# A four-layer recurrent, attention and expert kernel: x loads ahead of the fills, norms ahead of the scatters, the bank released by the copy, all turns set anew

## Chip, core and metric
The kernel runs on one core of one Trainium2 chip. The metric is device microseconds (us) of one execution. Before the change three runs gave 809.56, 801.95 and 811.56 us; the median is 809.56 us.

## What is computed
Eight sequences of 256 tokens of 128 numbers pass through four layers. In outline (shapes as the kernel uses them):

```python
x = hidden_states                                  # 8 x 256 x 128
for layer in range(4):
    xn = (x - mean(x)) * rsqrt(var(x) + 1e-5)      # row norm, per token
    s = attention(xn)    # 0: Mamba-2 with a causal convolution over 4 steps, 1 and 2: gated linear, 3: softmax with rotary
    f = ffn(xn)          # 0 and 2: top 2 of 8 experts + shared experts, 1: ternary weights, 3: gated recurrence
    x = x + silu-like gate of f times s            # 'finish' in the kernel
```

In the first layer's attention the product `xn @ W_in` gives `z`, `xBC` and `dt`. `xBC` goes through `y = b + sum over k of xBC[t-3+k] * w[k]` and silu. The step sizes are `softplus(dt + dt_bias)`. The first layer's experts are chosen by `top_k(xn @ router_w + router_b, 2)`.

## The kernel before
The 2048 tokens are four blocks (`tb`) of 512; a layer and a block make a job. Each of the five engines has a program made of Python generators, one per stream of work: `N` the norms of the first layer, `A` and `B` the front and the back of attention, `D` the decay of the first layer, `R` the routing, `F` the feed-forward parts, `C` the combination of expert answers, `M` and `Y` the softmax attention, and so on. The table `ORDER` holds for each engine a text such as `N3 F3 A1`: the generators' steps are taken in that order, and so the order of each engine's queue is written out by hand. Between engines only semaphores order the work. Each instruction that others need adds one to its engine's semaphore, and a waiting engine holds up all that is queued behind the wait.

TensorE writes to eight banks of PSUM. `take(bank, lane, name)` waits until the step that last released the bank is done. A second table, `WARM`, gives for some of the 824 calls of `take`, by number, how many pairs of dummy matmuls (128x256, bf16, of the tile `ones`) TensorE runs after that wait, ahead of the other waits of the step. Below these are the fill pairs. They compute nothing that is used.

First layer, in the order in which a block's data passes (lines of the kernel before). `sync_program` loads x in four pieces, the constants and weights, and writes zeros from `acc` to two DRAM buffers `sent` (12 transfers, `zero`), which take the tokens sorted by expert. `prep` makes the norm: VectorE `bn_stats` (L1460) and `bn_aggr` (L1469), GpSimd the power -1/2 (L2181, L2185), VectorE `nm` (L1473), ScalarE the scaling into `own` (L1048), TensorE four transposes (L507), ScalarE the copy to `xT` (L1053). One set of `st`, `mv`, `rs` and `nm` serves all blocks. Still in `prep`, TensorE multiplies `xT` with 12 columns (L515), which gives the step sizes and the router's logits, and VectorE adds their biases (L1479, L1480). `route` on VectorE picks two experts per token for two blocks together (L1507 to L1549), TensorE ranks them (L606, L608), and `dispatch` (L1606 to L1674) computes for each token its row in `sent`, which is `place` (L1657). `send` on GpSimd then scatters 16 groups of 128 tokens with indirect DMAs (L2265), and SyncE fetches rows of `sent` for the experts (L2351), which TensorE turns at L883. `attn0_in` is the projection (L548), after which ScalarE reads the bank twice (L1103 copies it to `raw`, L1104 scales it into `xf`), and VectorE runs the convolution (L1747) and the silu (L1756). `attn0_decay` on GpSimd makes `lw` (L2202) for the TensorE products of L575.

Of the kernel before, what the change touches and what calls it, by code (L numbers as in the profile page):

```python
# [8 lines left out]
ALU = mybir.AluOpType  # L9
# [15 lines left out]
def counts(text):  # L25
# [22 lines left out]
    "scalar": steps(  # L48
# [12 lines left out]
    "vector": steps(  # L61
# [18 lines left out]
    "pool": steps(  # L80
# [4 lines left out]
    "sync": steps(  # L85
# [5 lines left out]
}  # L91
WARM = dict(counts(
# [56 lines left out]
def width(n):  # L149
    return slice(128 * n, 128 * n + 128)  # L150
# [103 lines left out]
def program(nc, d, out):  # L254
    ctx = ExitStack()
    with ctx:
# [229 lines left out]
        def tensor_program():  # L486
# [15 lines left out]
            def prep(l, tb):  # L502
# [7 lines left out]
                if l == 0:  # L510
# [3 lines left out]
                    for c in range(4):  # L514
                        mm = pe.matmul(b[:, 12 * c:12 * c + 12], xT[tb][:, width(c)], win[:, 768:780], start=True, stop=True)  # L515
# [2012 lines left out]
```

## Time and profile before

| | |
|---|---|
| median of three runs | 809.56 us (801.95 to 811.56) |
| the profiled execution itself | 804.93 us |
| span from its first to its last instruction | 803.6 us |
| TensorE busy (fill pairs included) | 729.7 us |
| VectorE, ScalarE, GpSimd busy | 500.5, 440.9, 250.9 us |
| mean granted TensorE clock | 0.952 |
| fill pairs in the table | 275 |

The profile shows one execution. Busy times are those of each engine within the span. The granted clock is given as a share of 2.4 GHz; 0.50 is 1.2 GHz. Time outside the span is 1.3 us in this execution.

### The profile page before, as it was taken

How to read it: one execution, taken by the hardware profiler on the slowest of the kernel's cores; microseconds unless marked ns; L12 is line 12 of the kernel's file. 1: busy time of each engine (PE TensorE's matmuls, PEld its weight loads, DVE VectorE, ACT ScalarE, POOL GpSimd, SP SyncE). 2: the span in 40 equal slices, each digit the busy share in tenths (PEclk: the TensorE clock that was granted, in tenths of full speed). 3: DMA queues.
4: the chain of work that ended last, by engine and by line, in shares of the span. 5: the costliest groups of instructions: out<-in, count | busy, mean ns of one | idle time of the engine just before them, and what ended most of it. 6: DMA issues, size and time to landing. Idle time of an engine off the chain costs nothing.

```text
span 803.6 us, 14875 instructions
## 1 busy us (share of the span) xinstructions
PE 729.7 (91%) x5704; PEld 577.1 (72%) x5704; DVE 500.5 (62%) x1333; ACT 440.9 (55%) x944; POOL 250.9 (31%) x267
## 2 busy tenths in 40 slices
PE   7789999899998799999899993989988799999996
PEld 4568777578876677778689982789868567768664
DVE  1846876458965776777443762436646568766652
ACT  4535786449895577686235652224432265554654
POOL 1483556461516611424630325343000520000000
PEclk8998999899999999999789997889999989999999
DMA  9721545036301220000127661427895703306100
GB/s 299 224 67 51 164 139 168 13 97 168 102 15 44 78 87 1 1 2 8 39 76 236 196 207 50 165 76 220 245 240 147 161 16 97 63 22 136 33 16 15
DMA packets 71221, 84.00 MB, mean 105 GB/s; under 512 B 7199, under 2 KB 55914, under 8 KB 71146
## 3 DMA queue, kind: packets, MB, share of 16 engines
q1 hardware_dynamic: 67054, 74.65, 32.3%
q0 software_dynamic: 4096, 8.40, 3.5%
q8 instruction: 45, 0.74, 0.4%
q14 instruction: 26, 0.21, 0.1%
HBM read 65.46 MB, written 17.43 MB: 103 GB/s over the span
## 4 chain that ended last, share of the span: by engine, by line
PE 74%; DVE 7%; ACT 5%; DMA 5%; POOL 4%; issue 3%; another core or an unknown queue 1%; SPq 1%; POOLq 0%; ACTq 0%; DVEq 0%
PE bank L932 4%; PE bank L941 4%; PE bank L852 4%; PE bank L723 4%; PE bank L864 3%; PE bank L498 3%; PE bank L499 2%; POOL sent L2265 2%; PE bank L539 2%; PE bank L677 2%; PE bank L700 2%; PE bank L810 2%; PE bank L593 2%; PE bank L896 2%; PE bank L906 2%
## 5 line engine op out<-in xcount | busy, mean ns | idle before, releaser
L1981 DVE TENSOR_REDUCE arena<-bank 128x2 f32<-128x512 f32 (+1 forms) x96 | 63.7, 684 | 22.3 <-PE bank L771 9.3
L1288 ACT ACTIVATE arena<-bank 128x512 f32<-128x512 f32 x96 | 55.8, 597 | 35.7 <-PE bank L794 27.1
L498 PE MATMUL bank<-ones 128*128 128x256 bf16 x275 | 69.2, 283 | 6.3 <-DVE arena L1925 3.5
L499 PE MATMUL bank<-ones 128*128 128x256 bf16 x275 | 69.0, 282 | 0.0
L932 PE MATMUL bank<-room 128*128 128x128 f32 x368 | 50.4, 282 | 3.6 <-DMA room<-in_wx 3.6
L941 PE MATMUL bank<-room,h 128*128 128x128 f32 x368 | 51.1, 283 | 2.6 <-DVE room L2079 1.3
L941 PEld LDWEIGHTS bank<-room,h 128*128 128x128 f32 x368 | 46.6, 197 | 5.1 <-issue 2.9
L932 PEld LDWEIGHTS bank<-room 128*128 128x128 f32 x368 | 46.4, 198 | 5.4 <-DMA room<-in_wx 4.1
L2181 POOL TENSOR_SCALAR rs<-mv 128x4 f32<-128x4 f32 x20 | 7.2, 361 | 111.4 <-DVE mv L1469 90.0
L1384 ACT ACTIVATE h<-bank,room 128x128 f32<-128x128 f32 x96 | 27.3, 368 | 26.7 <-PE bank L932 15.5
L2280 POOL DMA_INDIRECT win<-answer,arena x24 | 23.5, 978 | 58.9 <-DMA answer<-room 39.2
L2265 POOL DMA_INDIRECT sent<-own,arena x32 | 32.6, 1019 | 27.7 <-DVE arena L1657 18.8
L498 PEld LDWEIGHTS bank<-ones 128*128 128x128 bf16 x275 | 28.4, 103 | 17.0 <-DVE arena L1925 5.3
L1925 DVE TENSOR_TENSOR arena<-bank,cst 128x512 f32<-128x512 f32 x32 | 21.2, 687 | 30.6 <-remote 11.8
L2265 POOL DMA_INDIRECT sent<-own,room x32 | 36.4, 1138 | 12.0 <-issue 8.1
L1747 DVE SCALAR_TENSOR_TENSOR arena<-arena,col 128x512 f32<-128x512 f32 x48 | 35.4, 770 | 3.3 <-ACT arena L1104 3.3
L1315 ACT ACTIVATE h<-bank,col 128x512 f32<-128x512 f32 x24 | 16.1, 685 | 36.9 <-PE bank L852 32.5
L2064 DVE TENSOR_SCALAR h<-bank,room 128x128 f32<-128x128 f32 x88 | 24.7, 344 | 17.6 <-PE bank L932 14.8
L2280 POOL DMA_INDIRECT room<-answer,room x32 | 31.2, 976 | 13.9 <-issue 7.9
L499 PEld LDWEIGHTS bank<-ones 128*128 128x128 bf16 x275 | 27.8, 101 | 9.6 <-issue 4.9
L723 PE MATMUL bank<-xt,arena 128*128 128x64 f32 (+1 forms) x128 | 20.7, 314 | 13.3 <-DVE arena L1925 13.3
L723 PEld LDWEIGHTS bank<-xt,arena 128*128 128x128 f32 x128 | 21.1, 245 | 16.1 <-DVE arena L1925 14.6
(413 smaller groups left out, 2101.4 us busy)
## 6 DMA issues: line engine op xcount, KB each, us to landing
room<-in_wx SPq DMA_DIRECT2D x46, 578.0 KB
room<-in_wx SPq DMA_DIRECT2D x46, 257.0 KB
answer<-room SPq DMA_DIRECT2D x44, 128.0 KB
room<-sent SPq DMA_DIRECT2D x20, 256.0 KB
W<-part SPq DMA_DIRECT2D x12, 384.0 KB
room<-part SPq DMA_DIRECT2D x12, 384.0 KB
sent<-acc SPq DMA_DIRECT2D x10, 256.0 KB, 4.4
part<-arena SPq DMA_DIRECT2D x12, 128.0 KB
```

The source lines that it names most:

```text
L498: pe.matmul(banks[bank][:, 0:256], busy[:, 0:128], busy, start=True, stop=True)
L499: pe.matmul(banks[bank][:, 256:512], busy[:, 0:128], busy, start=True, stop=True)
L723: mm = pe.matmul(b[:, o + dv * h:o + dv * h + dv], AT[:, h, c, :], vv[:, c, dv * h:dv * h + dv], start=(q == 0), stop=(q == 0 or h == 3))
L852: mm = pe.matmul(b[:], w1[:, q // nh, width(q % nh)], src[:], start=True, stop=True)
L932: mm = pe.matmul(b[:, width(j)], xw1[slots(2, u)][:, width(j)], xsT[(s // 2) % 2][:, width(s % 2)], start=True, stop=True)
L941: mm = pe.matmul(banks[6][:, width(s % 2)], hid(2, "x", u)[:, width(j)], xw2[slots(2, u)][:, j, :], start=(j == 0), stop=(j == 3))
L1288: act.activation(PT[n % 4], banks[(3, 6)[n % 2]][:], ACT.Exp).then_inc(*S.step("PT", tb, n))
L1384: a = act.activation(hid(2, "x", u)[:, width(j)], banks[4][:, width(j)], ACT.Relu, bias=xb1[slots(2, u)][:, j:j + 1])
L1747: dve.scalar_tensor_tensor(out=xj, in0=raw[:, j, :, k:k + 256], scalar=K("conv_w", 4 * j + k), in1=xj, op0=ALU.mult, op1=ALU.add).then_inc ...
L1981: dve.tensor_reduce(mx[:, tb % 2, bb, int(k < 2), h:h + nh], banks[1 + n % 2][:].rearrange("p (h t) -> p h t", h=nh), AX.X, ALU.max).then_ ...
L2265: pool.indirect_dma_start(sent[h], bass.IndirectOffsetOnAxis(ap=place[l, h][:, n:n + 1], axis=0), own[:, h, n % 8, :], None).then_inc(*DMA ...
L2280: pool.indirect_dma_start(gx[l][4 * k + c], None, answer[h], bass.IndirectOffsetOnAxis(ap=place[l, h][:, n:n + 1], axis=0)).then_inc(*DMA[ ...
```

## The change
1. SyncE issues the loads of x for blocks 2 and 3 before `bias0`, `W_out` and the first six zero writes.
2. In the first layer the step sizes and logits leave `prep` and become a stream of their own, `L`, on TensorE and VectorE. The norms, still `N`, can then be placed without them. The fourth norm's step on GpSimd now comes before the 16 scatters.
3. ScalarE's second read of the projection takes the copy in SBUF (`raw`) instead of the bank. The bank is released after the copy, and ScalarE waits for its own copy before the second read.
4. `ORDER` is new throughout, for all four layers, and so is `WARM`, which now holds 412 pairs instead of 275.

```diff
     "pool": steps(
-        "N2 C1 D1 N2 B1 N1 R1 N1 A1 N3 F1 R8 N1 R8 N1 R1 N1 D1 B1 D1 B1 D2 B6 D1 R2 N1 R5 B1 R4 D2 R1 B1 D1 B1 R1 D1 "
...
+        "N4 C1 N2 F1 N2 R1 A1 N2 D1 B1 N2 R3 N1 R13 D2 B1 D1 R1 D1 B7 R6 B1 D1 R4 D1 R3 D2 B1 D1 R2 D1 B2 R1 B2 D1 R1 "
...
 WARM = dict(counts(
-    "0:10 6:3 7:5 8:2 10:6 11:6 14:4 16:3 18:1 27:2 30:1 44:3 56:1 57:2 64:2 68:5 70:5 75:2 84:4 95:3 96:4 97:2 "
...
+    "0:16 1:2 5:3 8:3 10:14 11:2 14:7 15:8 16:4 17:5 20:1 26:1 27:1 42:1 43:1 59:3 66:9 67:3 69:13 75:2 76:6 85:3 "
...
@@ tensor_program
-                if l == 0:
-                    b = take(1, V, "logits", tb)
-                    T.wait_ge(*DMA["win"].all())
-                    T.wait_ge(*S.end("xT", l, tb))
-                    for c in range(4):
-                        mm = pe.matmul(b[:, 12 * c:12 * c + 12], xT[tb][:, width(c)], win[:, 768:780], start=True, stop=True)
-                    mm.then_inc(*T.step("dt", tb))
-                    yield
...
+            def times(tb):
+                b = take(1, V, "logits", tb)
+                T.wait_ge(*DMA["win"].all())
+                T.wait_ge(*S.end("xT", 0, tb))
+                for c in range(4):
+                    mm = pe.matmul(b[:, 12 * c:12 * c + 12], xT[tb][:, width(c)], win[:, 768:780], start=True, stop=True)
+                mm.then_inc(*T.step("dt", tb))
+                yield from ()
...
-                    b = take(0, S, "raw", tb, j)
+                    b = take(0, S, "rawcopy", tb, j)
...
+                "L": chain(times(tb) for tb in range(4)),
@@ scalar_program, attn0_in
-                    act.copy(raw[:, j, :, 3:259], b)
-                    act.activation(xf[:, j, :].rearrange("p (b t) -> p b t", b=2), b, ACT.Identity, scale=K("conv_w", 4 * j + 3),
-                                   bias=K("conv_b", j)).then_inc(*S.step("raw", tb, j))
+                    act.copy(raw[:, j, :, 3:259], b).then_inc(*S.step("rawcopy", tb, j))
+                    S.wait_ge(*S.end("rawcopy", tb, j))
+                    act.activation(xf[:, j, :].rearrange("p (b t) -> p b t", b=2), raw[:, j, :, 3:259], ACT.Identity,
+                                   scale=K("conv_w", 4 * j + 3), bias=K("conv_b", j)).then_inc(*S.step("raw", tb, j))
@@ vector_program: the two additions after "dt" leave prep in the same way and become times(tb)
@@ sync_program
+            for i in range(2, 4):
+                load(f"x{i}", x[:, 4 * i:4 * i + 4, :], xd[:, 4 * i:4 * i + 4, :])
             load("w0", bias0[:], d["bias0"])
             load("w0", wout[:], d["W_out"].rearrange("(j p) o -> p j o", p=128))
             zero(0)
-            for i in range(2, 4):
-                load(f"x{i}", x[:, 4 * i:4 * i + 4, :], xd[:, 4 * i:4 * i + 4, :])
             zero(1)
```

How the queues change at three places. First GpSimd's queue from the norms to the first decay products, before the change:

```order
L2181 TENSOR_SCALAR rs<-mv 128x4
L2185 TENSOR_TENSOR rs<-rs,mhalf 128x4
L2265 DMA sent0<-own,room 2944x128 x16
L2181 TENSOR_SCALAR rs<-mv 128x4
L2185 TENSOR_TENSOR rs<-rs,mhalf 128x4
L2202 TENSOR_TENSOR W1<-cst,dtb 128x512
```

and after it:

```order
L2188 TENSOR_SCALAR rs<-mv 128x4
L2192 TENSOR_TENSOR rs<-rs,mhalf 128x4
L2188 TENSOR_SCALAR rs<-mv 128x4
L2192 TENSOR_TENSOR rs<-rs,mhalf 128x4
L2272 DMA sent0<-own,room 2944x128 x16
L2209 TENSOR_TENSOR W1<-cst,dtb 128x512 x2
```

The pair of the fourth norm has moved from behind the scatters to ahead of them; the decay products stay behind.

Second VectorE's queue at the very start (masks are L2154 to L2160), before:

```order
L1473 SCALAR_TENSOR_TENSOR nm<-mv,rs 128x4
L2154 CAST idb<-cst 128x128
L2155 TENSOR_TENSOR mts0<-cst 128x128
L2159 TENSOR_SCALAR mts0<-mts0 128x128
L2160 TENSOR_SCALAR mts1<-cst 128x128
L1479 TENSOR_TENSOR room<-bank1,col 128x16
L1480 TENSOR_TENSOR gt<-bank1,col 128x32
L1460 BN_STATS st<-x 128x6 x4
L1469 BN_AGGR mv<-st 128x2 x4
```

and after:

```order
L1478 SCALAR_TENSOR_TENSOR nm<-mv,rs 128x4
L1465 BN_STATS st<-x 128x6 x4
L1474 BN_AGGR mv<-st 128x2 x4
L1478 SCALAR_TENSOR_TENSOR nm<-mv,rs 128x4
L1465 BN_STATS st<-x 128x6 x4
L1474 BN_AGGR mv<-st 128x2 x4
L2160 CAST idb<-cst 128x128
```

The second and third norm no longer stand behind the first block's logits.

Third TensorE's queue behind the first fill pairs (L498 and L499 are a fill pair, L852 the shared experts' first product), before:

```order
L507 MATMUL bank0<-cst,own 128x128 x4
L515 MATMUL bank1<-win,xT0 128x12 x4
L852 MATMUL bank4<-xT0,W0 128x512
L852 MATMUL bank5<-xT0,W0 128x512
L852 MATMUL bank4<-xT0,W0 128x512
L852 MATMUL bank5<-xT0,W0 128x512
L498 MATMUL bank0<-ones 128x256
```

and after:

```order
L525 MATMUL bank1<-win,xT0 128x12 x4
L855 MATMUL bank4<-xT0,W0 128x512
L509 MATMUL bank0<-cst,own 128x128 x4
L855 MATMUL bank5<-xT0,W0 128x512
L500 MATMUL bank4<-ones 128x256
```

The second block's transposes stood behind four of the shared experts' products and now stand behind one.

## Rows read from the trace of the kernel before

**Rows 1.** The page's first line.

```profile
span 803.6 us, 14875 instructions
```

**Rows 2.** Busy time by stretch; after PEclk the granted clock, DMA share, GB/s.

```profile
0.00:60.00 60.00, 46.05 (x248) 31.77 (x249) 30.20 (x123) 28.77 (x50) 28.59 (x36) 0.93 0.64 197
60.00:240.00 180.00, 169.67 (x1101) 135.65 (x1101) 129.62 (x311) 126.14 (x300) 77.24 (x81) 0.97 0.35 102
240.00:500.00 260.00, 232.46 (x1689) 192.40 (x1689) 160.40 (x450) 149.61 (x300) 99.77 (x102) 0.95 0.25 80
500.00:600.00 100.00, 92.38 (x654) 79.66 (x655) 51.24 (x147) 35.21 (x88) 27.00 (x28) 0.91 0.62 186
600.00:804.00 204.00, 189.12 (x2017) 137.64 (x2016) 129.06 (x305) 101.18 (x207) 18.34 (x20) 0.97 0.30 71
```

**Rows 3.** GpSimd in order of time: start, us, instruction; first scatters to decay.

```profile
31.55 1.22 POOL L2265 DMA_INDIRECT sent<-own,room  x1 [1.73 <-DVE room L1657]
...
42.21 0.96 POOL L2265 DMA_INDIRECT sent<-own,room  x1 [0.30 <-issue]
...
48.96 0.96 POOL L2265 DMA_INDIRECT sent<-own,room  x1 [0.30 <-issue]
...
54.02 0.95 POOL L2265 DMA_INDIRECT sent<-own,room  x1 [0.30 <-issue]
...
55.32 1.04 POOL L2185 TENSOR_TENSOR rs<-rs,mhalf 128x4 f32<-128x4 f32 x1
56.35 1.03 POOL L2202 TENSOR_TENSOR W<-cst,dtb 128x512 f32<-128x512 f32 x1
```

**Rows 4.** VectorE in order of time, 11 to 57 us.

```profile
11.67 0.86 DVE L1460 BATCH_NORM_STATS2 st<-x 128x6 f32<-128x128 f32 x4
...
20.77 0.17 DVE L1479 TENSOR_TENSOR room<-bank,col 128x16 f32<-128x16 f32 x1 [6.25 <-PE bank L515]
...
31.06 0.17 DVE L1657 CAST room<-W 128x16 int32<-128x16 f32 x1
...
56.39 1.01 DVE L1473 SCALAR_TENSOR_TENSOR nm<-mv,rs 128x4 f32<-128x4 f32 x1 [5.40 <-POOL rs L2185]
```

**Rows 5.** TensorE in order of time, 2 to 63 us.

```profile
2.06 0.42 PE L498 MATMUL bank<-ones 128*128 128x256 bf16 x1
...
2.48 0.42 PE L498 MATMUL bank<-ones 128*128 128x256 bf16 x1
...
8.42 0.63 PE L507 MATMUL bank<-cst,own 128*128 128x128 f32 x4 [2.32 <-ACT own L1048]
...
11.29 6.46 PE L852 MATMUL bank<-xT,W 128*128 128x512 f32 x8
...
18.68 0.27 PE L498 MATMUL bank<-ones 128*128 128x256 bf16 x1
...
18.90 0.27 PE L498 MATMUL bank<-ones 128*128 128x256 bf16 x1
...
58.76 1.19 PE L584 MATMUL bank<-arena 128*128 128x256 f32 x2 [3.86 <-DVE arena L1756]
```

**Rows 6.** ScalarE in order of time, the two reads of the first projection.

```profile
22.08 0.59 ACT L1103 COPY arena<-bank 128x512 f32<-128x512 f32 x1 [1.45 <-PE bank L548]
22.56 0.78 ACT L1104 ACTIVATE arena<-bank,col 128x512 f32<-128x512 f32 x1
```

**Rows 7.** TensorE groups: busy us, mean ns, then idle before and releasers.

```profile
L548 PE MATMUL bank<-xT,win 128*128 128x512 f32 x32 | 16.9, 608 | 3.7 <-ACT arena L1104 2.7 <-DVE sz L1767 0.9
```

**Rows 8.** Stretches of 4 us at the lower clock, columns as in Rows 2.

```profile
60.00:64.00 4.00, 4.00 (x15) 3.07 (x15) 2.13 (x9) 0.59 (x1) 0.35 (x1) 0.50 0.00 0
...
396.00:400.00 4.00, 4.00 (x22) 3.94 (x21) 1.46 (x4) 0.38 (x1) 3.47 (x4) 0.50 0.15 49
```

**Rows 9.** Who waited, 480 to 510 us: us, times, longest.

```profile
DVE arena L1925 <- remote: 11.1, 1, 11.1
PE bank L723 <- DVE arena L1925: 10.8, 1, 10.8
```

More of the change, by code:

```diff
@@ L1474, in prep @@
                 yield
-                if l == 0:
-                    V.wait_ge(*T.end("dt", tb))
-                    V.wait_ge(*V.since(tb >= 2, "picked", 0, 0))
-                    both = banks[1][:, 0:48].rearrange("p (c n) -> p c n", c=4)
-                    dve.tensor_tensor(h4(dt0[:, tb, :]), both[:, :, 0:4], r4(K("dt_bias", 0, 4)), ALU.add)
-                    dve.tensor_tensor(g8(0)[:, 4 * (tb % 2):4 * (tb % 2) + 4], both[:, :, 4:12], K("router_b", 0, 8).unsqueeze(1).broadcast_to([128, 4, 8]),
-                                      ALU.add).then_inc(*V.step("logits", tb))
-                    yield
                 if l == 2:
@@ L1493, in prep, with times @@
                         V.wait_ge(*t)
+            def times(tb):
+                V.wait_ge(*T.end("dt", tb))
+                V.wait_ge(*V.since(tb >= 2, "picked", 0, 0))
+                both = banks[1][:, 0:48].rearrange("p (c n) -> p c n", c=4)
+                dve.tensor_tensor(h4(dt0[:, tb, :]), both[:, :, 0:4], r4(K("dt_bias", 0, 4)), ALU.add)
+                dve.tensor_tensor(g8(0)[:, 4 * (tb % 2):4 * (tb % 2) + 4], both[:, :, 4:12], K("router_b", 0, 8).unsqueeze(1).broadcast_to([128, 4, 8]),
+                                  ALU.add).then_inc(*V.step("logits", tb))
+                yield from ()
             def tail(l, tb, bank, scale):
@@ L2164, in vector_program @@
                 "N": chain(prep(0, tb) for tb in range(4)),
+                "L": chain(times(tb) for tb in range(4)),
                 "A": chain((attn0_in, gla_in, gla_in, heads3)[l](l, tb) for l, tb in JOBS),
```

122 rows, old and new, of tables (ORDER, WARM) are left out of this document.

## Prediction
> **What bounds the kernel now.** I read the page first, then busy times by stretch, then the chain of waits, then the timeline of each engine over the first 70 us, where the change has its named edits. The span is 803.6 us [rows 1]; the execution took 804.93 us, so 1.3 us lie outside the span, and it was 4.6 us faster than the median of 809.56 us. The stretches show who is the bound: TensorE is busy 46.05 of 60 us, 169.67 of 180, 232.46 of 260, 92.38 of 100 and 189.12 of 204 [rows 2]. Idle are therefore 13.95, 10.3, 27.5, 7.6 and 14.9 us, together 74 us. From 60 us on TensorE is nearly always occupied, and only there can time be won if TensorE waits less, runs fewer fill pairs or runs at the higher clock. Of the fill pairs one matters: the distance from pair to pair. It is 2.48 - 2.06 = 0.42 us at 1.2 GHz and 18.90 - 18.68 = 0.22 us at 2.4 GHz [rows 5]. So 275 pairs are about 275 x 0.216 = 59 us of TensorE's queue, and idle plus fill together is 133 us.
>
> The first 60 us are another case. There the chain of waits passes through GpSimd. The expert rows are placed at 31.06 us [rows 4]; 16 scatters follow from 31.55 to 54.97 us; behind them in the same queue stands the fourth norm, done at 56.4 us, and then the decay products that start at 56.35 us [rows 3]. VectorE has `nm` of that norm in its queue and sits idle 5.40 us in front of it [rows 4], with the silu behind it, for which TensorE waits 3.86 us [rows 5]. Then the clock is at 1.2 GHz: the stretch 60 to 64 us reads 0.50 with TensorE busy throughout [rows 8].
>
> **The change part by part.**
>
> *x loads and norms ahead.* Before, the second block's `bn_stats` starts at 11.67 us [rows 4], because the first block's logits are queued ahead of it. Now it can start when the first `nm` is done, about 6.5 us, or when x has landed, at the latest about 9. The norms pass one after another through one set of buffers: stats and aggregate, power, `nm`, scaling. For the first block all of it, the load included, ends with the transposes at 8.42 us [rows 5]; for the next I estimate half of that, 4.1 us, since its load and statistics lie beside the first block's. So I put the second block's transposes at 12.5 us. On TensorE they now stand behind one product of 128x512 instead of four; the four take 6.46 us [rows 5], 1.6 each, so 4.8 us go from ahead of them. The copy, two more products and three fill pairs follow, and the 12 columns come at about 17 us. In the kernel before VectorE gets them at 20.77 us [rows 4]. I take 3.5 us, with 2 and 5 as ends.
>
> *From logits to place.* This takes 31.06 - 20.77 = 10.3 us [rows 4]. In the new queue of VectorE the third `bn_stats`, two convolution steps and a wait for ScalarE's exponential no longer stand in it, some 3.5 us; but 14 fill pairs stand ahead of the ranking matmul on TensorE (6 before), 14 x 0.216 = 3.0 us, behind a projection. So ranking waits for the fills about 1 to 2 us. Net gain 1.5 us, ends 0 and 3.5. Place comes near 26 us, and the scatters start 5 us earlier. Their length I leave at 23.4 us, so they end at 50.
>
> *Fourth norm and decay.* VectorE's stall of 5.40 us [rows 4] goes, and with it TensorE's 3.86 us. What is late next is the same queue: the decay products still stand behind the scatters, now at 50 us instead of 56.35 us, 1.3 us of this from the norm moved away. SyncE's fetch of the sorted rows waits for the last scatter and moves by the same 5 us. So the front gains 5 us, not 5 + 5.4: the stall ran beside the scatters. Ends: 1 and 9.
>
> *The bank released by the copy.* The second read is 0.78 us and starts 0.48 us after the first [rows 6]. Now it waits for the copy's end, 0.59 us, some 0.15 us more for each of 16: 2.4 us on ScalarE, which is idle beside TensorE. A next projection can start 0.7 us sooner. TensorE waited for this read 2.7 us in all [rows 7], both times in the front, where the scatters decide. I count 0, ends -2 and +2. Two more table loads of 1.3 us fall to ScalarE in the front; they hide in the same way.
>
> *Fill pairs.* 412 - 275 = 137 more, 29.6 us of queue at the higher clock. I placed each pair by the time at which the step of the same name ran before. Up to 60 us there are 23 more (5.0 us), hidden beside the scatters. From 60 to 500 us there are 118 more (25.5 us), after that 4 fewer. The idle time from 60 to 500 us is 37.8 us [rows 2], 11 of it in one hole [rows 9]. So what is added is about what TensorE waits there anyway outside the hole. A pair costs nothing where the step behind it waits longer than the pair, and 0.216 us where it doesn't. Ends 0 and 25.5; I take 3, near the lower end, because idle and added fill are of one size.
>
> *The clock.* The shares of the clock below 1 in [rows 2] sum up: 0.07 x 60 + 0.03 x 180 + 0.05 x 260 + 0.09 x 100 + 0.03 x 204 = 37.7, which at 0.50 is 75 us at 1.2 GHz. Were TensorE busy in all of them, 37 us could be given back. The one that I can trace to its cause follows TensorE's idle time of 3.86 us [rows 5]; with more of the idle filled, some should fall away. Each 4 us like those at 60 and at 396 us, busy throughout at 0.50 [rows 8], cost 2 us. I take two such pieces, 4 us, with ends 0 and 16.
>
> The Trainium skill, page TensorE: Matmul & The Clock Gate, section "What's actually happening", says that the throttled clock is the default and activity releases it; by that rule alone every added fill pair helps. The first pairs agree: they run 0.42 us apart, later ones 0.22 [rows 5].
>
> *The new turns in the other three layers.* The same instructions in another order; no row prices it. I take 0, ends -8 and +8.
>
> Sum on the profiled execution: 804.9 - 5 (front) + 3 (fills) - 4 (clock) = 798.9. Against the median, 4.6 us more: 803.5 us, 0.7% faster.
>
> **The rivals.**
>
> *Fills exposed (slower).* If the new order waits elsewhere or less, the pairs of 60 to 500 us lie in front of ready work: 804.9 - 5 + 25.5 + 4.6 = 830 us. It decides from the point where more than 9 us, 42 pairs, of the 118 are not covered. For it speaks that in 60 to 240 us 62 pairs (13.4 us) are added where only 10.3 us are idle; against it that each pair costs little and the idle time after 240 us is larger.
>
> *The front gain is eaten (no change).* The first six scatters take 42.21 - 31.55 = 10.7 us, 1.78 each, while VectorE is dense with convolution; the four from 48.96 to 54.02 us take 1.27 each [rows 3], with VectorE nearly idle. If all 16 go at 1.78, they take 28.5 instead of 23.4 us, and 5.1 of the 5 us are gone: 808 us. The Trainium skill, page SBUF — State Buffer, section "SBUF: two separate sides", says that a VectorE operation with two SBUF inputs can hold a port pair against GpSimd for its whole duration. It speaks against moving scatters beside more convolution; the two rates of the scatters agree with it.
>
> *The hole closes (faster).* At 488 us VectorE waits 11.1 us for something that the profile cannot name, and TensorE 10.8 us for VectorE [rows 9]; ScalarE and SyncE stand at the same time, and I count one piece at the lower clock behind it, 2 us, as behind the hole at 55 us [rows 8]. In another order it may not happen: 803.5 - 11 - 2 = 790.5 us. If, instead, the clock gives back 16 us rather than 4, the result is 791.5 us.
>
> **How the numbers follow.** Forecast 0.53 at 803.5 us (own range 795 to 814), front gain eaten 0.14 at 808, fills exposed 0.13 at 830, hole closed or clock kept 0.20 at 790. A measurement of this kernel can tell about 2% from no change, 16 us: below 793.4 is faster, above 825.8 slower. The last rival lies to three quarters below 793.4, and 0.03 of the forecast does: 0.18. Of exposed fills 0.09 lies above 825.8, and 0.02 of unpriced turns: 0.11. The rest is 0.71. The range of 785 to 823 leaves out the larger part of the exposed fills and the tail of the fast side, together under 0.2.
>
> **What the new profile would show.** The first scatter at 26 to 27 us, the last at about 50. No idle time of VectorE in front of a `nm` near 51 us. The decay products right behind the scatters. TensorE idle time well below 74 us, near 45, with the fill groups at 412 each. A mean clock above 0.96. If the idle time falls by less than the 25 us of added pairs, they were exposed. Wrong I would be above all by the unpriced order of layers 1 to 3, where four fifths of the time lie.

## The result, and the profile after

| kernel | median | lowest to highest | ratio to before |
|---|---|---|---|
| before, ten runs beside the changed one | 808.26 us | 801.95 to 811.56 | |
| changed, ten runs | 825.3 us | 819.7 to 832.05 | 1.021 (1.017 to 1.024) |

The change makes the kernel 2.1% slower, 17 us. The forecast was 803.5 us, with a range from 785 to 823. The profiled execution of the changed kernel took 826.37 us. The ratios here and below use only the executions within about 1.5% of the fastest of their kernel; for e14, the run with the lowest ratio, these are 6 of 12, and the mean of all 12 is 0.990 of before and not 0.988.

The first line of its page and its stretches, which answer to [rows 1] and [rows 2] (columns as there):

```profile
span 825.1 us, 15422 instructions
```

```profile
0.00:60.00 60.00, 53.24 (x323) 38.67 (x324) 32.70 (x135) 34.75 (x57) 29.62 (x38) 0.97 0.66 202
60.00:240.00 180.00, 175.34 (x1215) 144.49 (x1214) 124.44 (x310) 126.40 (x299) 79.75 (x82) 0.98 0.36 102
240.00:500.00 260.00, 242.46 (x1767) 201.87 (x1765) 156.85 (x432) 143.72 (x287) 96.08 (x98) 0.94 0.25 78
500.00:600.00 100.00, 89.69 (x619) 79.09 (x620) 48.24 (x138) 34.05 (x82) 30.40 (x31) 0.85 0.49 151
600.00:826.00 226.00, 199.91 (x2060) 147.78 (x2058) 135.28 (x319) 105.96 (x221) 18.71 (x20) 0.94 0.34 81
```

TensorE is busier than before in each of the first three stretches, its idle time falls from 74.0 to 64.5 us, and still the span is 21.5 us longer. What it is busier with can be counted. In the traces I took for each product of `ones` the time from its start to the next start (or its end, if sooner); 11 pairs of them belong to the computation, and the rest are fill pairs:

| profiled execution | products of ones | other TensorE work | idle | span |
|---|---|---|---|---|
| before | 69.5 us | 660.1 us | 74.0 us | 803.6 us |
| changed | 100.5 us | 660.1 us | 64.5 us | 825.1 us |
| difference | +31.0 | 0.0 | -9.5 | +21.5 |

In this count the whole loss stands in the first column: 31 us of fill pairs were added, and they took the place of 9.5 us of waiting. It is a count and not yet a cause. That the other work comes out equal is partly luck (it is 669.8 us in e1, which has the old turns and pairs), and the two profiled executions lie 21.5 us apart, the medians 17.

The front went as forecast in its order, with the scatters 3.3 us earlier and not 5. GpSimd (scatters are L2272, decay products L2209), for [rows 3]:

```profile
28.27 1.52 POOL L2272 DMA_INDIRECT sent<-own,room  x1 [9.08 <-DVE dtb L1710]
...
50.29 1.39 POOL L2272 DMA_INDIRECT sent<-own,room  x1 [0.30 <-issue]
51.69 2.05 POOL L2209 TENSOR_TENSOR W<-cst,dtb 128x512 f32<-128x512 f32 x2
```

VectorE, for [rows 4]: the second block's statistics, its logits, the place, and the fourth `nm`, before which it no longer waits:

```profile
8.39 0.87 DVE L1465 BATCH_NORM_STATS2 st<-x 128x6 f32<-128x128 f32 x4 [1.72 <-DMA x<-in_x]
...
18.52 0.17 DVE L1496 TENSOR_TENSOR room<-bank,col 128x16 f32<-128x16 f32 x1 [0.70 <-PE bank L525]
...
20.00 0.15 DVE L1478 SCALAR_TENSOR_TENSOR nm<-mv,rs 128x4 f32<-128x4 f32 x1
27.79 0.17 DVE L1663 CAST room<-W 128x16 int32<-128x16 f32 x1
```

ScalarE's two reads, for [rows 6], and TensorE's groups of the projection and of the first fill product, for [rows 7]:

```profile
27.60 0.59 ACT L1107 COPY arena<-bank 128x512 f32<-128x512 f32 x1 [1.22 <-PE bank L551]
28.22 0.81 ACT L1109 ACTIVATE arena<-arena,col 128x512 f32<-128x512 f32 x1
```

```profile
L551 PE MATMUL bank<-xT,win 128*128 128x512 f32 x32 | 16.7, 603 | 0.0
L500 PE MATMUL bank<-ones 128*128 128x256 bf16 x412 | 102.6, 283 | 13.3 <-DVE arena L1931 5.7 <-DVE jk L1811 3.3 <-POOL ones L2295 1.7
```

The stretch from 60 to 64 us, at 0.50 before, is at 1.00 now. Elsewhere the lower clock is still there, as from 548 to 552 us (for [rows 8]). The hole of [rows 9] is there too, and now ScalarE stands longest in it:

```profile
548.00:552.00 4.00, 2.26 (x10) 2.29 (x11) 3.30 (x10) 1.14 (x4) 0.00 (x0) 0.50 0.17 29
```

```profile
ACT h L1389 <- PE bank L935: 20.1, 2, 19.1
...
DVE h L2070 <- remote: 6.7, 1, 6.7
```

**Drift.** The matmuls of both kernels carry the same step names, so each step's start can be compared. The changed kernel is ahead by 8.7 us at 72 us and by 5.5 us at 232 us, level near 345, behind by 10.7 at 485, by 3.3 at 541 and by 16 us at 554 us; at the end by 21. Most conspicuous is the jump of 12.7 us between 541 and 554 us. It misled me: I took it for the cause until the experiments spoke against it.

### The profile page after: what moved, and what is told of

It reads as the page before. It is cut to its first block, busy times and chain, and to the rows that moved or that the text cites. A ratio compares the mean times of both kernels' runs of the same rounds, so it can differ in the third digit from the quotient of the medians.

```text
span 825.1 us, 15422 instructions
## 1 busy us (share of the span) xinstructions
PE 760.6 (92%) x5978; PEld 611.9 (74%) x5978; DVE 497.5 (60%) x1333; ACT 444.9 (54%) x946; POOL 254.6 (31%) x267
## 4 chain that ended last, share of the span: by engine, by line
PE 82%; DMA 6%; ACT 3%; DVE 3%; another core or an unknown queue 2%; issue 1%; SPq 1%; ACTq 0%
PE bank L500 5%; PE bank L501 5%; PE bank L935 4%; PE bank L726 4%; PE bank L944 4%; PE bank L867 4%; PE bank L855 4%; PE bank L909 3%; PE bank L899 3%; DMA part<-arena 2%; PE bank L680 2%; PE bank L542 2%; PE bank L703 2%; PE bank L813 2%; PE bank L767 2%
## 5 line engine op out<-in xcount | busy, mean ns | idle before, releaser
L500 PE MATMUL bank<-ones 128*128 128x256 bf16 x412 | 102.6, 283 | 13.3 <-DVE arena L1931 5.7
L501 PE MATMUL bank<-ones 128*128 128x256 bf16 x412 | 102.1, 282 | 0.1
L500 PEld LDWEIGHTS bank<-ones 128*128 128x128 bf16 x412 | 42.3, 103 | 30.5 <-DVE arena L1931 6.1
L935 PE MATMUL bank<-room 128*128 128x128 f32 x368 | 53.1, 289 | 9.1 <-issue 4.9
L935 PEld LDWEIGHTS bank<-room 128*128 128x128 f32 x368 | 48.2, 202 | 12.3 <-issue 6.3
L944 PE MATMUL bank<-room,h 128*128 128x128 f32 x368 | 54.0, 292 | 2.7 <-issue 1.3
L944 PEld LDWEIGHTS bank<-room,h 128*128 128x128 f32 x368 | 49.6, 207 | 5.8 <-issue 3.7
L501 PEld LDWEIGHTS bank<-ones 128*128 128x128 bf16 x412 | 41.8, 101 | 13.0 <-issue 6.3
L2272 POOL DMA_INDIRECT sent<-own,room x32 | 36.9, 1152 | 18.3 <-DVE dtb L1710 9.1
L2272 POOL DMA_INDIRECT sent<-own,arena x32 | 32.0, 1000 | 31.1 <-DVE arena L1663 21.9
L1931 DVE TENSOR_TENSOR arena<-bank,cst 128x512 f32<-128x512 f32 x32 | 20.9, 687 | 30.8 <-remote 10.3
L2070 DVE TENSOR_SCALAR h<-bank,room 128x128 f32<-128x128 f32 x88 | 24.7, 343 | 18.2 <-PE bank L935 11.4
L1320 ACT ACTIVATE h<-bank,col 128x512 f32<-128x512 f32 x24 | 16.3, 685 | 27.0 <-PE bank L855 21.5
L2209 POOL TENSOR_TENSOR W<-cst,dtb 128x512 f32<-128x512 f32 x16 | 18.9, 1182 | 34.0 <-DVE dtb L1743 18.7
L2192 POOL TENSOR_TENSOR sc<-sc,mhalf 128x16 f32<-128x16 f32 (+1 forms) x12 | 28.8, 2402 | 0.5
```

What stands on the lines that cost most here:

```text
L500: pe.matmul(banks[bank][:, 0:256], busy[:, 0:128], busy, start=True, stop=True)
L501: pe.matmul(banks[bank][:, 256:512], busy[:, 0:128], busy, start=True, stop=True)
L935: mm = pe.matmul(b[:, width(j)], xw1[slots(2, u)][:, width(j)], xsT[(s // 2) % 2][:, width(s % 2)], start=True, stop=True)
L944: mm = pe.matmul(banks[6][:, width(s % 2)], hid(2, "x", u)[:, width(j)], xw2[slots(2, u)][:, j, :], start=(j == 0), stop=(j == 3))
L2272: pool.indirect_dma_start(sent[h], bass.IndirectOffsetOnAxis(ap=place[l, h][:, n:n + 1], axis=0), own[:, h, n % 8, :], None).then_inc(*DMA ...
```

## The experiments

Ratios are to the kernel before, run beside it on the same chip, with 95% intervals (later chips ran the kernel before at 810 to 815 us, so only ratios are compared). "Old" and "new" turns are the tables `ORDER` of before and changed; "by name" means that a fill count goes with the step it stood at.

| run | turns | pairs | ratio |
|---|---|---|---|
| e1 | old, with the code's named edits | 275 old | 0.998 (0.993 to 1.003) |
| e2 | new to 505 us, then old | 415 | 1.011 (1.002 to 1.020) |
| e3 | old to 495 us, then new | 273 | 1.009 (1.003 to 1.015) |
| e4 | new | 275 old | 1.013 (1.004 to 1.023) |
| e12 = e4 again | new | 275 old | 1.010 (1.005 to 1.014) |
| e5 = changed again | new | 412 new | 1.020 (1.014 to 1.026) |
| e6 | old | 412 new | 1.021 (1.016 to 1.027) |
| e7 | new from 495 to 603 us only | 269 | 1.015 (1.010 to 1.019) |
| e8 | new from 588 us only | 279 | 0.996 (0.991 to 1.000) |
| e9 | new to 505, old to 588, new | 279 | 1.008 (1.004 to 1.012) |
| e10 | new, a row of transfers parted | 412 new | 1.018 (1.012 to 1.025) |
| e11 | new, eight transfers left out | 412 new | 1.021 (1.014 to 1.028) |
| e13 | old, code of before | none | 0.995 (0.992 to 0.999) |
| e14 | new | none | **0.988 (0.983 to 0.994)** |
| e15 | new to 236, old to 588, new | 279 | 0.996 (0.993 to 0.999) |
| e16 | old | 275 old + 60 in 228 to 370 us | 1.018 (1.012 to 1.024) |
| e17 | as e9 | none | 0.991 (0.987 to 0.995) |
| e18 | new | 65, first 60 us only | 0.991 (0.987 to 0.994) |

**First: edits, halves, or pairs.** e1 keeps the new code and takes back tables alone; e2 and e3 splice the tables: on each engine the steps that the first kernel had done by the cut, then what is left in the other's order. e4 takes back the pairs.

```diff
 e1:  ORDER, WARM  = before's (each old N step that held the logits is now an L step)
 e2:  ORDER[e] = new[e][:n] + [s for s in old[e] if s not in new[e][:n]]   # tensor n = 549, vector 718
 e4:  WARM = {step: before's count for the step of the same name}
```

> The changed kernel's code (x loads ahead, bank released by the copy, logits as a stream of their own) but with every engine's turns as before, the logits again right behind their norm, and the 275 old fill pairs at the same steps. If the turns or the fills made the loss, this is at the level of before, 808 us within 4. If one of the named edits costs (ScalarE's wait for its own copy at each of 16 projections, 0.15 us each, or the zero writes pushed back), it reads above 815. The prediction counted the release of the bank at 0 (-2 to +2).

Measured 0.998: the x loads, the separate logits and the release of the bank are worth nothing that can be told from zero.

> New turns and new fills on all engines up to about 505 us, old turns and old fills for all steps that are left (415 pairs in all). If the loss is made by the new turns behind 505 us, as the drift of same-named TensorE steps says (+5 us at 508, +20 at 660), this gives 803 to 812 us. If the fill pairs made it (all 140 added ones are still in), it stays at 820 to 826 us.

> The reverse: old turns and fills up to about 495 us, new ones behind it (273 pairs). If the new turns behind 495 us make the loss: 820 to 826 us. If the added fill pairs do: 803 to 812 us.

> The changed kernel with the 275 fill pairs of before, at the steps of the same name. If the fills are exposed, as the second rival had it (25 to 30 us of queue in front of ready work): 800 us or a little over. If the turns make the loss: 820 us or more, above 825 where the added pairs kept the clock up. Half and half, with a clock as now, gives 812 us.

All three came out between the theories: 1.011, 1.009, 1.013. Neither half and neither table makes the loss alone. The drift, level at 345 us, had hidden this: the first half does not lose by then, yet with its pairs it costs 1.1% at the end.

**Second: a proper price of the pairs, and the second half cut in two.**

> The changed kernel once more, so that it stands beside the next three on one chip. The first result was 1.021 of the kernel before; every theory expects 1.017 to 1.025 here.

> The old turns with the 412 new fill pairs, each at the step of the same name. If added pairs are exposed wherever they stand, 137 pairs cost up to 25 to 30 us: 1.03 of before. If they lie in idle time that both orders have: within 0.005 of before. From the run with the new turns and the old fills (1.013 against 1.021) I expect that they cost some 6 us: 1.005 to 1.010.

> Old turns and fills, except for the steps from about 495 to 603 us (second half of layer 2: the last experts, the answers fetched by GpSimd in one row of 8 and 7 instead of 8, 4 and 3), which have the new turns and fills. If the stall at 545 us makes the second half's loss (TensorE drifts by 12 us from 541 to 554 us), this gives 1.006 to 1.012 and the run with the new end alone gives 1.000 to 1.004.

> Old turns and fills up to about 588 us, the new ones behind it (the entry into the softmax layer, where the table of angles and the heads are fetched, and the rest). If the second half's loss is made there: 1.006 to 1.012, and the run with the new middle reads 1.000 to 1.004. If both share it: 1.003 to 1.007 each.

e6 missed my 1.005 to 1.010 by far: in the old turns the 137 pairs alone cost 2.1%, as much as the whole change. In its profile the products of ones take 99.2 us against 68.0 in e1's, on chips of like speed: 31 us of queue for a loss of 20. e7 and e8 put the second half's loss at the steps of 495 to 603 us: e7 lost more than expected (1.015), e8 nothing (0.996). But e3, which has the new turns of both, reads 1.009, less than e7 alone.

**Third: the stall at 545 us.** VectorE (L1931 reads the products of L703, L2097 mixes expert answers) and GpSimd in the changed kernel:

```profile
542.18 0.61 DVE L2097 SCALAR_TENSOR_TENSOR xt<-wout,arena,xt 128x128 f32<-128x128 f32 x2
547.55 0.69 DVE L1931 TENSOR_TENSOR arena<-bank,cst 128x512 f32<-128x512 f32 x1 [4.77 <-PE bank L935]
```

```profile
539.02 0.95 POOL L2287 DMA_INDIRECT win<-answer,arena  x1 [1.58 <-DVE xt L2097]
...
546.53 0.95 POOL L2287 DMA_INDIRECT wout<-answer,arena  x1 [0.30 <-issue]
```

TensorE finished the product that the first L1931 needs (L703, 541.62 us, 1.16 us long) at 542.8 us, yet VectorE starts it at 547.55, at the end of seven indirect transfers in one row. In the kernel before this row was broken into four and three by a wait of 3.6 us. e10 breaks it again, e11 leaves out the eight transfers of that block (their data are then stale):

```diff
 e10, ORDER["pool"]:
-        "C6 A1 C4 R1 C5 B1 C1 B1 A5 C1 A3 C1 A1 C16 A7"
+        "C6 A1 C4 R1 C2 B1 C4 B1 A5 C1 A3 C1 A1 C16 A7"
 e11, fetch():
+                            if (l, tb) == (2, 1):
+                                DMA[f"back{k}"].mark("back", l, tb, k)
+                                yield
+                                continue
```

> The changed kernel with three of GpSimd's steps moved: the three transfers that made the row of four into a row of seven (539 to 547.5 us) now stand behind the first step of the last block's norm in layer 2 (about 559 us), beside the fourth. If the row of seven stalls the other engines, the idle stretch of VectorE and ScalarE at 543 to 549 us and the drift of 12 us from 541 to 554 us go, and with 3.75 us later gates the time is 1.008 to 1.014 of before. If the order on TensorE and VectorE makes the stall, it stays where it is: 1.020 or above.

> The changed kernel without the eight indirect transfers that fetch the expert answers of layer 2's second block (the mix then reads what the buffers held). If these transfers stall the engines: no idle stretch at 543 to 549 us, no lower clock behind it, and 1.005 to 1.012 of before. If the stall is a wait on the other engines' order: 1.018 to 1.022.

In e11 the stall is gone; in e10 VectorE's wait there shrank from 4.77 to 2.06 us. VectorE of e11 at the same place has no wait, and the 16 us around it (columns as in the stretches; changed kernel first, e11 second) are busy throughout at full clock:

```profile
549.85 1.29 DVE L1931 TENSOR_TENSOR arena<-bank,cst 128x512 f32<-128x512 f32 x2
551.06 0.68 DVE L2028 SCALAR_TENSOR_TENSOR xt<-th,xt 128x512 f32<-128x512 f32 x1
```

```profile
543.00:559.00 16.00, 12.07 (x68) 11.64 (x68) 5.61 (x14) 2.45 (x8) 3.56 (x4) 0.65 0.33 106
```

```profile
546.00:562.00 16.00, 16.00 (x154) 15.52 (x151) 12.41 (x41) 5.11 (x15) 3.14 (x2) 1.00 0.48 158
```

The drift from 541 to 554 us fell from 12.7 to 4.8 (e10) and 2.9 us (e11). But the time did not: 1.018 (expected 1.008 to 1.014) and 1.021 (expected 1.005 to 1.012). Behind 594 us, where the changed kernel drifts by 5.5 us more, e10 drifts by 13 and e11 by 15. That the gain is given back there is not shown, since e1, with the old turns and pairs, drifts by some 7 us there too. So GpSimd's row of transfers is shown to be the cause of this stall. That the stall is not the cause of the loss rests on the times: without it the whole interval of e11 (from 1.014) lies above what was expected; that of e10 reaches down to 1.012. The other two of this group:

> New turns up to about 505 us but with the old fill pairs there, old turns and fills from there to about 588 us, new turns and fills behind it (279 pairs). The end alone gave 0.996 of before. If the fill pairs are all that cost time in the first 505 us, and the new turns there win what the drift shows (6 to 7 us at 110 to 220 us), this gives 0.985 to 0.995, faster than both kernels. If the new turns of the first part win nothing by 505 us: 0.995 to 1.000.

> The new turns with the 275 old fill pairs, again, in more rounds: the first time gave 1.013 (1.004 to 1.023). In the old turns the 137 added pairs cost 17 us. If they are as exposed in the new turns: 0.998 to 1.002. If the new turns cover two thirds of them, as the first run says: 1.010 to 1.016.

e9, with the old pairs and without the new middle, should have been the fastest and was 1.008. e12 settles e4: taking the 137 pairs out of the new turns wins 1.0%. New turns with the old pairs are still 1.0% slower than old turns with them.

**Fourth: how many pairs pay at all.**

```diff
-WARM = dict(counts("0:16 1:2 5:3 8:3 ... 823:1"))
+WARM = dict(counts(""))
```

> The kernel before with no fill pair at all. The 286 pairs of products of ones (275 of the table) take 69.5 us of TensorE's queue in its profile. If they are exposed like the added ones (two thirds), it gives 0.94 to 0.96 of before. If they pay for themselves by holding the clock, the clock falls below 0.90 and the time is 1.00 to 1.03.

> The changed kernel with no fill pair at all. If the new turns alone cost 1 per cent, this is 0.5 to 1.5 per cent above the old turns without fills. If the new turns only wait where the old fills don't fit them, it is at or below them.

> New turns up to about 236 us with old fills, old turns and fills to about 588 us, new ones behind it. The drift of the run with new turns up to 505 us and old fills gains 6 us up to 232 us against the run with the new end alone (which is 0.996 of before). If the new turns cost their 1 per cent between 236 and 505 us: 0.988 to 0.993, and faster than both kernels. If the front's gain is eaten later anyway: 0.994 to 1.000.

> The old turns and old fill pairs, except at the steps between 228 and 370 us, which have the new number of pairs (60 more, 13 us of queue). All 137 added cost 1.021, and in that profile 16.8 of the 20 us were lost between 232 and 369 us. If the loss is where it shows: 1.012 to 1.018. If pairs cost alike everywhere: 1.008 to 1.010.

Here the cause came out. Without pairs the old turns are at 0.995, between the two theories of e13, and the new turns at 0.988. So the new turns are not 1% slower but 0.7% faster (0.988 / 0.995; the two intervals meet at 0.992 to 0.994), and the changed kernel without its pairs beats both kernels. Its page and stretches, which answer to those of the changed kernel above:

```profile
span 800.7 us, 13796 instructions
```

```profile
0.00:60.00 60.00, 44.04 (x168) 29.36 (x169) 29.38 (x122) 32.34 (x53) 26.25 (x36) 0.77 0.67 201
60.00:240.00 180.00, 160.60 (x996) 126.47 (x997) 134.06 (x328) 129.54 (x308) 83.26 (x85) 0.98 0.36 102
240.00:500.00 260.00, 230.19 (x1563) 189.90 (x1560) 161.38 (x446) 146.92 (x295) 99.78 (x100) 0.91 0.27 84
```

From e14 to the changed kernel, both as profiled, the products of ones grow by 97.4 us (3.1 to 100.5), the idle time falls by 41.6 (106.1 to 64.5) and the other work by 31.4 (691.5 to 660.1): 24 us longer. The pairs do hold the clock, 0.942 against 0.923. As 0.058 and 0.077 of the spans, doubled, that is 96 against 123 us at the lower level, and at half speed at most 13 of the 31 us (the rest I have not separated). They cost more than they give.

e16 shows one stretch at its full price: 60 pairs, 13 us of queue, cost 1.8%, 14 us, where TensorE of the kernel before was idle 11.4 us of the 142 (228 to 370 us: 130.62 busy), so little was covered in the end.

A small group shows the full price. TensorE of the changed kernel, the last product of five pairs (from 374.17 us) and the ranking product behind them, and VectorE, which needs it:

```profile
375.15 0.27 PE L501 MATMUL bank<-ones 128*128 128x256 bf16 x1
375.26 0.42 PE L609 MATMUL bank<-W,ones 128*128 128x72 f32 x2
```

```profile
375.95 0.23 DVE L1612 COPY W<-bank 128x72 f32<-128x72 f32 x1 [1.26 <-PE bank L611]
```

In e14 the same copy (L1604 there) waits 0.18 us:

```profile
364.60 0.23 DVE L1604 COPY W<-bank 128x72 f32<-128x72 f32 x1 [0.18 <-PE bank L603]
```

The five pairs take 1.09 us of TensorE's queue, and VectorE waits 1.08 us more. The pairs stand ahead of the product that another engine is waiting for.

The largest group shows the other side. The last pair of its 18 and the step behind it (the hidden product of the ternary layer), and ScalarE, which needs that product:

```profile
268.02 0.27 PE L501 MATMUL bank<-ones 128*128 128x256 bf16 x1
268.13 1.02 PE L971 MATMUL bank<-W,xT 128*128 128x512 f32 x2
```

```profile
269.19 0.60 ACT L1407 ACTIVATE W<-bank 128x512 f32<-128x512 f32 x1 [0.55 <-PE bank L971]
```

The 18 pairs ran from 264.20 us, 3.9 us, and L971 started 0.11 us after the last one, which is their own distance. It had been ready before the first of them: in the kernel all that it waits for stands ahead of or in its `take`, and the pairs come behind that. In e14 the same product (L963 there) follows the one ahead of it at once, and TensorE waits two products later, for ScalarE:

```profile
258.85 1.02 PE L963 MATMUL bank<-W,xT 128*128 128x512 f32 x2
259.71 0.60 PE L970 MATMUL bank<-cst,W 128*128 128x128 f32 x4
260.14 1.06 PE L978 MATMUL bank<-W,h 128*128 128x128 f32 x8
264.39 0.66 PE L970 MATMUL bank<-cst,W 128*128 128x128 f32 x4 [3.19 <-ACT W L1399]
```

ScalarE had other work until then, so the pairs, 3.9 us ahead of this product, made it wait only 0.55 us. From this product's slot to the first product of `xT` with `gkw` it is 12.7 us in e14 (258.85 to 271.55) and 13.8 in the changed kernel (264.20 to 278.04), with 31 pairs, 6.8 us, in it. Most of this cluster is covered, though the step behind it starts at once.

Over the trace, 128 of the 133 groups of pairs of the changed kernel (391 of the 412 pairs, 89 us) are followed by their step with less than 0.35 us of waiting; before, 98 of 107 groups (245 pairs, 55 us). That alone does not make them exposed, because the step may have become ready while the pairs ran. So I took for each group the end of the instructions that its step waits for. In 109 groups (332 pairs, 77.4 us) these are instructions of other engines, or there are none; the other 24 wait for transfers and are left out. In 88 of the 109 the step was ready before the first pair, and 63.4 of the 77.4 us lie behind the moment at which the step was ready. In the kernel before it is 34.4 of 48.3 us (83 groups). The added 29 us are thus all in front of ready steps; how much of each group reaches the end of the span depends on what the other engines do meanwhile.

e15 (0.996) equals e8, which has the new end alone. By the drift to 232 us e15 is some 3 us ahead of e8, and it loses 5 us from there to 369 us, right behind its cut: new turns up to 236 us keep nothing when the old ones follow.

**Last: do any pairs pay, and the stall once more.**

> No fill pair at all; new turns up to about 505 us, old turns to about 588 us, new ones behind it. The new turns without pairs gave 0.988; in their profile 541 to 554 us still loses 12 us and 501 to 594 us 6 us net, the old turns there lose nothing. If the stall's time is really lost: 0.978 to 0.984. If it is given back at the entry to the softmax layer, as in the two runs that took the stall away: 0.985 to 0.992.

> The new turns with the 65 new pairs of the first 60 us alone. There TensorE waits for loads and scatters, and without pairs 27 us behind 23 us run at the lower clock. If pairs pay where the engine waits anyway: 0.978 to 0.985. If the front is set by the scatters and the clock there doesn't matter: 0.985 to 0.992, as with no pair.

0.991 and 0.991, both within each other's and e14's intervals (and each from 11 executions, where e14 has 6). The 65 pairs of the front win nothing, though TensorE waits there. In e17 the drift from 541 to 554 us is 0.9 us, against 12.4 in e14, and still the old turns in place of the stalled middle win nothing, now with no pair in the way.

## Why the prediction was wrong

*Fill pairs, +3 us: the step that failed.* The prediction took them near zero "because idle and added fill are of one size". The sizes were right: 60 to 500 us had 37.8 us idle [rows 2] and got 118 more pairs. But the idle time there fell only to 22.2 us (4.66 and 17.54 in the stretches after), and equal totals say nothing about places. At their steps the 137 pairs cost 17 us in the old turns (e6) and about 8 in the new ones (e5 and the first result against e12 and e4). The added fill time lies in front of ready steps almost whole (29 us more of it by the count above). The upper bound of 25.5 was a fair one; the value inside it was chosen by a comparison of sums. With no pair as the base, the pairs of the changed kernel cost 3.2% (0.988 to 1.020), some 26 us, those of before 0.5%, 4 us: the difference of 22 us is the loss and more.

*Clock, -4 us: wrong, nothing was given back.* The mean fell from 0.952 to 0.942 in the profiled executions, 77 to 96 us at the lower level; but it differs from execution to execution (0.938 to 0.954 for the changed kernel), and in e5, beside the kernel before, the medians are 0.945 and 0.946. So it did not rise; that it fell is not shown. The rule of the Trainium skill (page TensorE: Matmul & The Clock Gate, section "What's actually happening"), that activity releases the clock, holds as a direction: with no pair the clock is 0.92. That a pair therefore helps did not follow: the kernel at 0.92 is the faster one.

*Other layers' turns, 0 us (-8 to +8).* Alone and without pairs, all of the turns and edits together are worth -0.7%, -5.7 us; with the old pairs they are +1.0% (e12), 8 us. The term had no single value: the same 275 pairs cost 0.5% in the old turns (e13) and 2.2% in the new ones (1.010 against 0.988). The prediction priced turns and pairs as a sum; they are not one.

*Front, -5 us: right in mechanism, 3.3 us of 5 at the scatters, and its worth is not shown.* The scatters ran from 28.3 (26 to 27 forecast) to 51.7 us (50), 3.3 us earlier and not 5. The fourth `nm` came at 20.0 us with no stall in front of it, the second block's logits at 18.5 us (17), and the decay products right behind the scatters. The drift was 8.7 us ahead at 72 us. Of this e15 kept nothing at the end. It may be part of e14's 5.7 us; no run has the front alone without pairs.

*Release of the bank, 0 us.* Held: TensorE's wait of 2.7 us [rows 7] for the second read is 0.0 now, and e1 reads 0.998.

*Rivals.* "Fills exposed" came nearest, with 0.13 to its name, but its 830 us is near for partly other reasons. It put 25.5 us on the added pairs, which measured about 8 in the new turns; the rest of the loss is what the other 275 pairs cost there, which it did not have. A sign of it had been in the trace: the steps behind 98 of 107 groups of the old pairs started at once. "Front gain eaten" by slower scatters did not: 16 took 23.4 us, as before. "The hole closes" did not: in the changed kernel ScalarE stands 19.1 us in it, the lower clock there lasts from 493 to 517 us, and a second stall opened at 544.

*Open.* e7 says that the new turns from 495 to 603 us cost 1.5% between old ones, e9 against e12 and e17 against e14 that they cost nothing between new ones. A splice may cost something by itself, at its two seams; this was not tried.

## What to carry to other kernels

Price filler work group by group, not by totals. If the step behind a group starts at once, that is a warning and no more: look when what it waits for was done, and whether the engine that it feeds then stands idle, because there the group delays the very wait it should cover. When an order changes, run it first with no fillers: that separates the two, and here the plain version was the fastest of all. A conspicuous stall is a suspect, not a verdict; take it away and look at the end of the span before blaming it.

## What the chip showed that I had not expected

While GpSimd issues indirect transfers in one row (1.26 us apart), VectorE and ScalarE can both stand idle though their inputs are ready. In the changed kernel they do so from 543.5 to 547.5 us, from the fourth of seven transfers to the row's end: the products that their next instructions wait for were done at 542.8 and 543.9 us. In e11, without eight of the transfers, this is gone. In the kernel before both are idle from 488.7 to 492.7 and from 494.9 to 499.8 us, from about the tenth of 16 scatters until just behind the last. What blocks them no trace here names.

A lower mean clock can go with a faster kernel: e14, profiled at 0.923, takes 0.988 of the time of the kernel before, profiled at 0.952.
